# Seven phases on one core: context loads ahead of the late weights, written-out expert loops, and a reordered feed-forward

### What does this kernel compute?

```python
x = x + xattn0(ln(x), ctx)      # query from x, keys and values from ctx (64,128,128), 16 heads;
                                # inside: x1 = ln(q + att) * g1 + b1
                                #         y  = ln(x1 + gelu(x1 @ W1 + b1) @ W2 + b2) * g2 + b2'
x = x + mamba(ln(x))            # in_proj, conv, selective scan over 64 tokens, out_proj
x = x + moe0(ln(x))             # 8 experts, top 2, 128 -> 512 -> 128, relu
x = x + xattn1(ln(x), ctx)
x = x + attn1(ln(x))            # grouped keys, alibi, plus a second softmax over every 64th key
x = x + moe1(ln(x))             # 8 experts, top 1, gelu
```

### What was edited?

- X comes in four transfers with a semaphore each; the statistics of a quarter start when it is there, in written-out code. The moments of X, and the clearing of vsb and vones, come ahead of the wait for the constants.
- The first two context tiles are queued between the constants and the late weights; all other context tiles stay behind the late weights.
- At the end of attention A the variance and root of tiles 0 to 27 are computed ahead of the last tile's closing; those of the last four tiles in the feed-forward. The first norm of a chunk moves from VectorE to ScalarE (Identity with a scale and a bias per row, the bias being -mean*rstd). The transposes go to bank 6 instead of bank 0.
- In the feed-forward the variance of a chunk comes ahead of the closing of the chunk before, so that the statistics of X are taken in with the variance two chunks on.
- In both expert phases the loops over tiles are written out on TensorE, ScalarE, VectorE and SyncE.

```diff
 MASKED = -float(2 ** 100)
-NORMS = ("A", "F1", "U", "B", "C", "V")
+NORMS = ("A", "F0", "F1", "U", "B", "C", "V")
 TOP = 30.0
...
             QN = BPT * HG * SEQ
+            def load(sp, t, p=None):
+                p = parity(t, p)
+                ctx_t = src["ctx"].rearrange("(t b) k d -> t k b d", b=BPT)
+                sp.dma_start(ctxb[:, p, :, :],
+                             ctx_t[bass.ds(t, 1), :, :, :].rearrange("a k b d -> k (a b) d")
+                             ).then_inc(ctx_in[p], 16)
+
+            def sync_first(sp):
+                if a == "B":
+                    sp.wait_ge(Z["tr_done"], base["tr_done"])
+                load(sp, 0)
+                load(sp, 1)
+
             def sync(sp):
...
                     return
-                ctx_t = src["ctx"].rearrange("(t b) k d -> t k b d", b=BPT)
-
-                def load(t, p=None):
-                    p = parity(t, p)
-                    sp.dma_start(ctxb[:, p, :, :],
-                                 ctx_t[bass.ds(t, 1), :, :, :].rearrange("a k b d -> k (a b) d")
-                                 ).then_inc(ctx_in[p], 16)
-
                 if a == "B":
-                    sp.wait_ge(Z["tr_done"], base["tr_done"])
-                load(0)
-                load(1)
+                    sync_first(sp)
                 with sp.Fori(0, (TILES - 2) // 2) as i:
...
                         sp.wait_ge(Z["tr_done"], base["tr_done"] + 2 * i + p + 1)
-                        load(2 * i + p + 2, p)
+                        load(sp, 2 * i + p + 2, p)
             def tensor(pe):
...
                 project_out(LAST)
-            def vector(dve):
+            def clear(dve):
                 nc.vector.memset(vsb[:], 0.0)
...
                 dve.drain()
+
+            def vector(dve):
+                if a != "A":
+                    clear(dve)
                 if a == "A":
...
                     dve.drain()
-
-                moments_vector(dve, a)
+                    if a == "A" and isinstance(t, int) and t == LAST - 1:
+                        feed["most_variance"](dve)
+                    if a == "A" and isinstance(t, int) and t == LAST:
+                        feed["most_moments"](dve)
+
+                if a != "A":
+                    moments_vector(dve, a)
                 norm(0)
...
             def scalar(act):
-                moments_scalar(act, a)
+                if a != "A":
+                    moments_scalar(act, a)
                 act.wait_ge(Z["ones_ready"], base["ones_ready"] + 1)
...
                         values_out(t + 2, p)
+                    if a == "A" and isinstance(t, int) and t == LAST:
+                        moments_scalar(act, "F0")
                 turned(0)
...
                     for k in range(TPC):
-                        last = nc.tensor.transpose(PS[:, 0, k * P:(k + 1) * P], x1s[:, q, k, :], ident[:])
+                        last = nc.tensor.transpose(PS[:, TR, k * P:(k + 1) * P], x1s[:, q, k, :], ident[:])
                     last.then_inc(Z["tr_done"], 1)
...
                 loaded_late(act)
-                moments_scalar(act, "F1")
                 def evacuate(c):
                     act.wait_ge(Z["tr_done"], c + 1)
-                    nc.scalar.activation(x1T[:], PS[:, 0, :], ACT.Copy).then_inc(Z["xT_ready"], 1)
+                    nc.scalar.activation(x1T[:], PS[:, TR, :], ACT.Copy).then_inc(Z["xT_ready"], 1)
                 def chunk(c, q):
...
                         evacuate(c + 1)
+                    if not isinstance(c, int) or c + 2 < CHUNKS:
+                        prepare(act, c + 2, q)
                     if not is_first(c):
                         root(act, c - 1)
+                prepare(act, 0, 0)
+                prepare(act, 1, 1)
+                moments_scalar(act, "F1")
                 evacuate(0)
...
                 return rows_in[name][:].unsqueeze(1).to_broadcast([P, TPC, D])
+            def prepare(act, c, q):
+                if not (isinstance(c, int) and c < 2):
+                    act.wait_ge(Z["x1_ready"], c - 1)
+                    act.wait_ge(Z["tr_done"], c - 1)
+                if isinstance(c, int) and c == 0:
+                    act.wait_ge(Z["shift_ready"], 1)
+                if isinstance(c, int) and c == CHUNKS - 1:
+                    act.wait_ge(Z["shift_ready"], 2)
+                for k in range(TPC):
+                    t = TPC * c + k
+                    last = nc.scalar.activation(x1s[:, q, k, :], tile_of(X1, t), ACT.Identity,
+                                                bias=shift1[:, bass.ds(t, 1)], scale=rstd[:, bass.ds(t, 1)])
+                last.then_inc(Z["n1_ready"], 1)
+
+            def shift(dve, ts):
+                nc.vector.scalar_tensor_tensor(shift1[:, ts], mean[:, ts], -1.0, rstd[:, ts], ALU.mult, ALU.mult
+                                               ).then_inc(Z["shift_ready"], 1)
+
+            def most_variance(dve):
+
+                variance(dve, lambda k: stats[:, MOST, k], lambda k: nt[:, k, MOST], mean[:, MOST], s("var_ready"))
+
+            def most_moments(dve):
+                dve.wait_ge(s("root_ready"), NORMS.index("F0") + 1)
+                correct_root(dve, lambda k: nt[:, k, MOST], rstd[:, MOST])
+                dve.drain()
+                shift(dve, MOST)
+
             def vector(dve):
+                variance(dve, lambda k: stats[:, REST, k], lambda k: nt[:, k, REST], mean[:, REST], s("var_ready"))
                 loaded_late(dve)
-                moments_vector(dve, "F1")
-
-                def prepare(c, q):
-                    if not (isinstance(c, int) and c < 2):
-                        dve.wait_ge(Z["x1_ready"], c - 1)
-                        dve.wait_ge(Z["tr_done"], c - 1)
-                    for k in range(TPC):
-                        last = normalised(X1, TPC * c + k, x1s[:, q, k, :])
-                    last.then_inc(Z["n1_ready"], 1)
+                dve.wait_ge(s("root_ready"), NORMS.index("F1") + 1)
+                correct_root(dve, lambda k: nt[:, k, REST], rstd[:, REST])
+                dve.drain()
+                shift(dve, REST)
                 def at(v, c):
+
+                    if isinstance(c, int) and c == CHUNKS:
+                        return v[:, CHUNKS:, 1, :]
                     return v[:, bass.ds(c, 1), :, :].rearrange("p a r k -> p (a r k)")
...
                                            tile_of(X1, TPC * c + k))
+                def temps(c):
+                    if isinstance(c, int) and c == CHUNKS:
+                        return lambda k: fnt[:, k, :].rearrange("p (r t) -> p r t", r=2)
+                    return lambda k: fnt[:, k, :]
+
                 def moments(c):
-                    variance(dve, lambda k: fst[:, bass.ds(c, 1), :, :, k].rearrange("p a r t -> p (a r t)"),
-                             lambda k: fnt[:, k, :], at(fmean, c), Z["var_ready"])
+                    if isinstance(c, int) and c == CHUNKS:
+                        st = lambda k: fst[:, CHUNKS:, 1, :, k]
+                    else:
+                        st = lambda k: fst[:, bass.ds(c, 1), :, :, k].rearrange("p a r t -> p (a r t)")
+                    variance(dve, st, temps(c), at(fmean, c), Z["var_ready"])
                 def correct(c):
                     dve.wait_ge(Z["root_ready"], c + 1)
-                    correct_root(dve, lambda k: fnt[:, k, :], at(frstd, c)).then_inc(s("F_moments"), 1)
+                    last = isinstance(c, int) and c == CHUNKS
+                    correct_root(dve, temps(c), at(frstd, c)).then_inc(s("F_moments"), 2 if last else 1)
                     dve.drain()
...
                     for k in range(TPC):
-                        nc.vector.bn_stats(fst[:, bass.ds(c + 1, 1), 1, k, :].rearrange("p a s -> p (a s)"),
+                        nc.vector.bn_stats(fst[:, bass.ds(c + 2, 1), 1, k, :].rearrange("p a s -> p (a s)"),
                                            tile_of(X, TPC * c + k))
                 def chunk(c, q):
-                    if not isinstance(c, int) or c + 2 < CHUNKS:
-                        prepare(c + 2, q)
                     if not is_first(c):
...
                     add_up(c, q)
+                    moments(c)
                     if not is_first(c):
                         close(c - 1)
-                    moments(c)
-
-                prepare(0, 0)
-                prepare(1, 1)
+
                 nc.vector.memset(fst[:], 0.0)
...
             def in_order(eng, step):
-                turns = (NT - 1 - NIN) // NIN
-                for j in range(NIN):
-                    step(j, j)
-                with eng.Fori(0, turns) as i:
-                    for q in range(NIN):
-                        step(NIN * i + NIN + q, q)
-                for j in range(NIN + NIN * turns, STEPS):
+                for j in range(STEPS):
                     step(j, j % NIN)
...
                     load(j, j)
-                with sp.Fori(0, NTB // NIN - 1) as i:
```

(48 more changed lines are left out.)

### What did one profiled run look like?

The page is one execution under the profiler, slowest core; times in us unless marked ns, Lnnn a source line. Parts: engine busy times, 40 slices in busy tenths (PEclk is TensorE's granted clock), DMA queues, the critical chain, the costliest instruction groups (busy, mean ns, idle before and its releaser), DMA issues.

```text
span 2046.9 us, 56316 instructions
## 1 busy us (share of the span) xinstructions
PE 1659.5 (81%) x20475; PEld 1092.8 (53%) x20476; DVE 1329.1 (65%) x2564; ACT 957.1 (47%) x2220; POOL 792.1 (39%) x541
## 2 busy tenths in 40 slices
PE   1999997767788778877763889389999979998585
PEld 1777774433333323332253778366676646666575
DVE  3666665758999999899964434555555556667423
ACT  1555554446666666666422555233343323332343
POOL 0111113435666676676636744211111022222553
PEclk9999998988889888988966989789999979997788
DMA  4000030000000000000002321400000300000223
GB/s 129 18 15 15 15 103 1 0 1 0 1 0 1 0 0 0 0 0 0 0 15 70 77 55 56 109 17 16 13 15 13 99 3 0 0 0 10 71 60 112
DMA packets 88425, 56.81 MB, mean 28 GB/s; under 512 B 15832, under 2 KB 81235, under 8 KB 88336
## 3 DMA queue, kind: packets, MB, share of 16 engines
q1 hardware_dynamic: 80128, 40.87, 7.7%
q0 software_dynamic: 7168, 12.71, 1.9%
q10 hardware_dynamic: 1040, 2.10, 0.4%
HBM read 38.71 MB, written 19.01 MB: 28 GB/s over the span
## 4 chain that ended last, share of the span: by engine, by line
PE 55%; DVE 23%; issue 6%; DVEq 4%; POOL 3%; DMA 3%; ACT 2%; POOLq 2%; SPq 1%; ACTq 0%
DVE hs L1341 11%; PE PS L487 7%; DVE PS L1335 6%; PE PS L1586 5%; PE PS L1575 4%; PE PS L524 4%; PE PS L492 3%; PE PS L531 3%; PE PS L1151 3%; PE PS L514 2%; PE PS L445 2%; PE PS L541 2%; PE PS L388 2%; POOL rows_by_expert L1846 2%; PE PS L465 2%
## 5 line engine op out<-in xcount | busy, mean ns | idle before, releaser
L824 POOL TENSOR_TENSOR qexp<-qT,mask 128x512 f32<-128x512 f32 (+1 forms) x96 | 127.4, 1327 | 734.4 <-DVE qT L629 458.4
L1400 POOL TENSOR_TENSOR hC<-hs,Cb 128x1024 f32<-128x1024 f32 x128 | 313.6, 2450 | 183.5 <-DVE hs L1341 151.7
L1341 DVE TENSOR_TENSOR_SCAN hs<-dA,PS 128x1024 f32<-128x1024 f32 x128 | 292.7, 2287 | 20.4 <-issue 20.1
L1151 PE MATMUL PS<-hC,ident 128*128 128x512 f32 x512 | 276.3, 667 | 13.0 <-POOL hC L1400 9.7
L641 DVE TENSOR_REDUCE negm<-PS 128x8 bf16<-128x1024 f32 (+1 forms) x160 | 195.0, 1219 | 57.9 <-PE PS L445 53.2
L786 ACT ACTIVATE pT<-PS 128x512 f32<-128x512 f32 x192 | 107.4, 595 | 163.6 <-PE PS L492 102.6
L1246 ACT ACTIVATE dA<-delta,Aneg 128x504 f32<-128x504 f32 x256 | 167.9, 705 | 21.7 <-DVE delta L1301 21.3
L1335 DVE TENSOR_TENSOR PS<-u,PS 128x1024 f32<-128x1024 f32 x128 | 157.1, 1228 | 27.5 <-PE PS L1163 11.4
L1151 PEld LDWEIGHTS PS<-hC,ident 128*128 128x128 f32 x512 | 104.8, 211 | 129.3 <-issue 101.2
L1586 PE MATMUL PS<-E_W,hT 128*128 x1024 | 145.1, 286 | 14.0 <-issue 10.9
L487 PE MATMUL PS<-qexp,kT 32*128 32x256 f32 x1024 | 144.9, 400 | 3.9 <-ACT pT L783 1.8
(11 more groups left out here) (284 smaller groups left out, 3327.3 us busy)
## 6 DMA issues: line engine op xcount, KB each, us to landing
xin<-rows_by_expert SPq DMA_DIRECT2D x128, 65.0 KB, 1.8
ctxb<-in_ctx SPq DMA_DIRECT2D x64, 128.0 KB, 2.1
E_W<-in_ffn_W SPq DMA_DIRECT2D x32, 256.0 KB, 5.6
yb<-rows_by_token_U SPq DMA_DIRECT2D x16, 256.0 KB, 4.7
rows_by_expert<-zrows SPq DMA_DIRECT2D x32, 65.0 KB
yb<-rows_by_token_V SPq DMA_DIRECT2D x8, 256.0 KB, 4.0
out<-X SPq DMA_DIRECT2D x8, 256.0 KB, 3.8
rows_by_expert<-XN,idx_g POOLq DMA_INDIRECT x96, 2.4
```

The source lines that it names most:

```text
L824: nc.gpsimd.tensor_tensor(qexp[:, p, 0:QN].rearrange("p (b h q) -> p b h q", b=BPT, h=HG), qT[:, p, :].rearrange("p (b q) -> p b q", b=BPT ...
L1151: last = nc.tensor.matmul(PS[:, B_Y[m], :], ident[:], hC[:, n % NX, m, :], start=n == 0, stop=n == DSTATE - 1)
L1341: nc.vector.tensor_tensor_scan(hs[:, n % NH, :, :].rearrange("p m n -> p (m n)"), dA[:, n % NA, :, :, :].rearrange("p m b q -> p (m b q)") ...
L1400: nc.gpsimd.tensor_tensor(hC[:, n % NX, :, :], hs[:, n % NH, :, :], Cb[:, n % 2, :].unsqueeze(1).to_broadcast([P, HALVES, CHUNK]), ALU.mul ...
```

### How long did it take before?

| | |
|---|---|
| median of 3 runs | 2049.23 us (2047.66 to 2054.95) |
| profiled execution | 2048.73 us, span 2046.9 us |
| busy share of the span | TensorE 81%, VectorE 65%, ScalarE 47%, GpSimd 39% |
| chain that ended last | TensorE 55%, VectorE 23%, issue 6% |
| load of X, in the chain | from 0.79 us, 12.16 us |
| VectorE's clearing of vsb (L603) | 1.87 us at 32.29 |
| first two context tiles queued | from 34.18 us |
| attention A's first transpose | 40.15 us |
| TensorE idle ahead of the feed-forward's first transpose | 9.63 us, to 337.23 |
| mamba's first transpose | 433.25 us |
| experts U and V on TensorE | 1103 to 1310 us, 1911 to 2027 us |
| GpSimd, each scatter and each store in U up to 1180 us | 0.96 and 1.00 us, with 0.30 idle before each |

### What was predicted before the run?

Work at four places was taken as serial with the rest, so gains there reach the end: start 14, feed-forward 15, tail 3, entry 5, experts 9 and 2 sum to 48, rounded to 44: 2005 us, between 1992 and 2022.

### Faster or slower?

Run time went down by 1.7%.

The changed kernel takes 2015.3 us (median of 4 runs, 2012.56 to 2019.62) against 2049.05 us before (median of 4 runs as well); the ratio is 0.9832, 95% interval 0.9806 to 0.9858. The profiled execution took 2019.62 us (span 2017.0), the slowest of the four, so that the spans of the two traces differ by 29.9 us where the medians differ by 33.8.

A forecast was written before the change was run, and what follows sets the result against it.

The forecast's parts named there:

- The start: Attention A's start: statistics by quarters bring the first norm near 24 us, 15 earlier; third context tile takes 1 to 2 back: 14.
- The entry of the feed-forward: Feed-forward entry: of 9.63 us during which TensorE is idle, about 5 us are saved.
- The chunks of the feed-forward: Feed-forward: six periods taking 65.8 us fall to 51, 8.5 each, with the root early and norm on ScalarE: 15 saved.
- the early root: Feed-forward: variance handed over before VectorE closes a chunk, so ScalarE reaches the gelus sooner; with ScalarE's norm, 8.5 us a chunk.
- The tail: End of the feed-forward: a shorter tail saves 3 us more.
- The experts: Expert loops written out: U's second half falls from 2.21 to 1.89 us a tile, 9 us over 32 tiles; V gives 2.
- The 2 us for V: Experts V: writing out the tile loops saves 2 us.
- The way to the other side: Straight-line code late on TensorE, 0.6 us on each of 96 tiles, and feed-forward at 11 us a chunk: 2085 us; slower 0.02.
- a rounding for collisions: Whole kernel: the summed saving of 48 us is rounded down to 44 for collisions.

### Why was the prediction right in direction and range, and which terms it had wrong?

The forecast was 2005 us, within 1992 to 2022; the kernel takes 2015.3 us, 33.8 less than before where 44 were forecast. The largest part of the gain is the earlier start, worth 14.5 us alone; the feed-forward gives 7.5 us in its chunks, 4.2 at its entry and 2.1 in its tail, the experts 4 to 6. The largest part of what is missing was lost in the feed-forward's chunks, where VectorE's operations were held up beside GpSimd's.

**The start** was forecast at 14 us: 15 earlier at the first norm, and 1 to 2 given back at the third context tile. The first norm moved from 39.75 to 24.41 us, as forecast, and with only the start changed on the old kernel the whole took 0.9929 of the time (0.991 to 0.9948), 14.5 us less: the term held. In the trace less of it is seen: attention A ended 12.0 us earlier, and 12.7 with only the start changed. What the forecast left out is TensorE's clock: behind a wait of 1.81 us for the third context tile the granted clock averaged 0.54 between 39 and 44 us, nearly all at the lower of its two levels (1.2 instead of 2.4 GHz). With that tile loaded among the late weights neither the wait nor the low clock was there, and the fourth tile's transposes came at 43.30 instead of 47.79 us, 4.0 us of it not from the earlier first norm. But that the wait causes the low clock is not shown. From the first norm to the fourth tile's transposes five kernels with this start took 20.7 to 23.4 us: in two of them there was no such wait and the clock stayed at 1.00, in a third there was no such wait either and the clock was 0.50 from 34 to 39 us. Two kernels with the old start took 21.5 and 24.5 us, so that 3 us of this stretch change from one execution to the next. Why the clock falls in some of them stays open.

**The entry of the feed-forward**, 5 us forecast, gave 4.2: TensorE's idle time ahead of its first transpose fell from 9.63 to 5.48 us. With the norm put back on VectorE it was 9.10 us, so this gain is that of the norm on ScalarE, which for the first chunks needs only the moments of the first 28 tiles.

**The chunks of the feed-forward** were the largest error. The forecast was 8.5 us a chunk, 15 us won; measured are 58.3 us for six, 9.7 each, and 7.5 us won. It was right that the variance ahead of the closing and the norm off VectorE relieve TensorE, and that ScalarE's added norms fit (they took 1.64 us a chunk, not 1.1; on VectorE the same six chunks took 60.3 us). The step that failed is the one from the early root to 8.5 us a chunk: it put the hold-up of VectorE's chain of variance and root beside GpSimd's work at nothing. In the kernel before, three operations of the variance (L255, L257, L259 there) took 0.17 us each; moved ahead of the closing, the same ones (now L257, L259, L261) run beside GpSimd's scales and shifts and took 0.95, 0.70 and 0.70 us on average. The old trace could have warned: behind its root, an operation of 8 columns (L271 there) took 1.0 us on average over six chunks. In the changed kernel's timeline of both engines:

```profile
347.20 1.27 POOL L904 TENSOR_TENSOR X<-X,ln_b 128x512 f32 x1 [0.15 <-issue]
347.56 0.93 DVE L257 TENSOR_TENSOR fnt<-fst 128x8 f32 x1 [0.20 <-issue]
...
348.42 0.16 DVE L258 TENSOR_TENSOR fnt<-fst 128x8 f32 x1
348.42 1.29 POOL L1075 TENSOR_TENSOR x1s<-x1s,ln_g 128x512 f32<-128x512 f32 x1
348.50 1.24 DVE L259 TENSOR_TENSOR fnt<-fst 128x8 f32 x1
...
349.86 1.26 POOL L1077 TENSOR_TENSOR x1s<-x1s,ln_b 128x512 f32<-128x512 f32 x1 [0.15 <-issue]
349.93 1.22 DVE L261 TENSOR_SCALAR fmean<-fnt 128x8 f32 x1 [0.19 <-issue]
...
351.62 0.20 DVE L267 RECIPROCAL fnt<-fnt 128x8 f32<-128x8 f32 x1
...
351.85 0.21 ACT L897 ACTIVATE fnt<-fnt 128x8 f32<-128x8 f32 x1 [2.74 <-DVE fnt L267]
```

Each held operation ends with the GpSimd operation that was running when it came: 348.49 with 348.47, 349.74 with 349.71, 351.15 with 351.12. Three of them put 2.9 us on one variance; ScalarE idles 2.74 us for it with its root, the gelus behind the root are late, and TensorE waits 2.90 us. From 341.07 to 391 us VectorE waits for no other engine: it had become the engine that sets the chunks. The main cause is shown by leaving GpSimd's two scales and two shifts per chunk out: the same operations of VectorE took 0.17 us, the addition of 512 columns that closes a chunk 0.69 instead of 1.36, and six chunks took 49.7 us, 8.3 each, the pace of TensorE. As no other engine waited for GpSimd in that stretch, the 8.6 us between 58.3 and 49.7 come from the hold-up; the forecast of 51 us had missed 7.3. They reach TensorE in two parts. In two of the six chunks it waits, 2.90 and 2.56 us, and the four matmuls behind each wait take 3.61 and 3.45 us instead of 1.88, with the granted clock at 0.54 from 354.3 to 357.9 us; without the scales and shifts the granted clock was 1.00 throughout. So some 3.3 us of the loss are the clock behind the waits. The Trainium skill, SBUF — State Buffer, section "Who interferes with whom", says that an operation of VectorE with two SBUF inputs contends with a GpSimd instruction that reads SBUF, and one with at most one SBUF input, outside the 2-port modes, does not. The traces agree for the operations with two inputs: with two temporaries in PSUM the product that writes frstd took 0.16 us on average instead of 0.40, while one further on with both inputs in SBUF rose from 0.16 to 0.64, and an addition of 512 columns with one input in PSUM took 0.68 us both beside GpSimd's scales and shifts and without them. An operation with a single SBUF input, the TENSOR_SCALAR that writes fmean, was held as well (0.70 us, and 0.17 with its input in PSUM); in which mode it ran no run here shows. Moving the two temporaries moved the six chunks only from 58.3 to 57.0 us, as the waits pass to the next such operation.

**The tail** of the feed-forward, 3 us forecast, gave 2.1: from chunk 7's first layer to mamba's first transpose 17.85 us became 15.76.

**The experts** were forecast at 9 us in U and 2 in V. In the two traces U's tiles took 6.1 us less, and with only the loops written out the whole gained 4.3 us (2.3 to 6.3). The place was right. In U's first half scatter and store on GpSimd set the pace at 2.57 us a tile, and nothing came (95.6 us before, 95.2 with only the loops written out). In the second half the loop's bookkeeping made VectorE the slower engine: its copies of weights start 2.05 us apart or more in the loop and mostly 1.97 written out, against 1.89 for a tile on TensorE. The size was off because the floor was taken from two neighbouring tiles, 1.89 us; over the 40 tiles of the second half the written-out code took 2.04 us a tile (81.7 us) where the loop took 2.18 (87.2 us), a difference of 0.14 and not of 0.32. The sum had two more slips: 0.32 us for 32 tiles are 10.2 us and not 9, and the last five of the 28 tiles measured as looped were written-out ones already, at 2.18 us each. The 2 us for V had no row behind them, and V gained nothing, 121.8 us before and 122.8 us with the loops written out: its loop had run at 1.90 us a tile in the second half already (L1586 at 1984.09, 1985.99, 1987.89). The way to the other side that the forecast named, code that arrives late and costs 0.6 us on each of 96 tiles, did not come either. The Trainium skill, Runtime: NRT & Kernel Launch, section "Instruction fetch mechanics", says that a taken branch costs an instruction fetch when its target lies outside the pages already loaded, and that full unrolling is preferred for it; V's loop, at 1.90 us a tile with and without branches, shows no such cost here.

In sum, 44 us forecast, 48 ahead of a rounding for collisions that no row supported, stand against terms of 12.0, 4.2, 7.5, 2.1 and 6.1 us in the traces, 31.9, less 2.9 between mamba's start and the experts', a loss that the other kernels with the same mamba did not show (670.1 to 673.2 us, against 672.2 before and 675.1 in the changed kernel's trace). That makes 29.0 of the 29.9 us between the spans. The medians differ by more, 33.8 us, as the profiled execution of the changed kernel was 4.3 us above its median and that of the kernel before within 0.4 of its own; where in the program an execution loses such 4 us stays open, with the clock at the start and the stretch behind mamba's start as two places where the traces differ. That the total missed by 10 us and not by 14 is luck: the rounding meant collisions, while what fell short were the chunks, by 7.5 us, and the experts, by some 5.

### What carries over to other kernels?

Before a stage is priced from the durations of short VectorE operations, look at what GpSimd does beside them: an operation of 8 columns with both inputs in SBUF cost 0.9 to 1.25 us instead of 0.17 where it met a running GpSimd tensor operation, and a reordering that moves a chain of them under GpSimd's work gives back part of what it wins. When a phase is pulled earlier, follow each later load of the same queue too, since the first one left behind can become the new wait (1.81 us here). Before a difference of 2 or 3 us in one stretch is put down to an edit, look at the same stretch in the other traces with the same code. A floor per tile is read from a long stretch, not from two neighbours.

### What did the runs show of the hardware that was not expected?

- TensorE's granted clock at the start of attention A differed between kernels with the same start. In two traces it averaged 0.54 and 0.55 between 39 and 44 us, behind a wait of 1.81 and 1.83 us for a load; in one it was 0.50 from 34 to 39 us without such a wait; in two it was 1.00 from 24 to 49 us. What decides between them is not shown. Nor does the granted clock tell all of it: two matmuls of a projection (L391) took 0.49 us at 31.54 in the changed kernel and 0.80 us at 31.49 with the norm put back on VectorE, at a granted clock of 1.00 in both.
- In the feed-forward a wait of TensorE of 2.90 us was followed by four matmuls that took 3.61 us, at a granted clock of 0.54; the four ahead of the wait had taken 1.88.
- VectorE's TENSOR_SCALAR with one SBUF input in float32 was held beside GpSimd as well (0.70 us on average at 8 columns, 0.17 alone), while its statistics operation was not: 294 ns on average beside GpSimd and 294 ns with GpSimd's scales and shifts left out.
- ScalarE's norm with scale and bias per row took 1.64 us for four tiles of 128 columns, VectorE's 1.1 us.
